# Three graph layers on one core: whose queue requests the rows of x for the residual in the third layer

## The diff under test

The function `load_x` moves from POOL's program to SP's. The bytes, the slots and the semaphores of arrival stay. POOL had it at offset 5 and SP has it at offset 4, as the last stage of its step, behind `store_blocks`; with POOL keeping no other stage of blocks, its program in this layer is the gathers alone. Where `i` is the block, the request waits until block `i - 5` is finished, and on SP it also stands behind the wait of `store_blocks` in the same step (block `i - 3` finished).

```diff
@@ SP @@
+                def load_x(i, u, t, v, w):
+
+                    after(sp, n.out, min(i + 1, BLOCKS - 1) if isinstance(i, int) else i + 1, U)
+                    two_blocks(sp, x, x_in, CIN, i, u, n.x[u // 2])
+
                 def store_blocks(i, u, t, v, w):
...
-                       lambda with_more: [two((10, 8, 10)[l], load_rows), windowed((6, 5, 8)[l] if with_more else WINDOW[l], load_window(window_slots(with_more)), with_more), two(0, store_blocks)],
+                       lambda with_more: [two((10, 8, 10)[l], load_rows), windowed((6, 5, 8)[l] if with_more else WINDOW[l], load_window(window_slots(with_more)), with_more), two(0, store_blocks)] + [two(4, load_x)] * (l == 2),
@@ POOL @@
-                    def load_x(i, u, t, v, w):
-
-
-                        after(pool, n.out, min(i + 1, BLOCKS - 1) if isinstance(i, int) else i + 1, U)
-                        pool.sem_inc(s_gate_pool, 1)
-                        two_blocks(pool, x, x_in, CIN, i, u, n.x[u // 2])
-
-                    return [blocks(5, load_more)] * with_more + [two(5, load_x)] * (l == 2)
+                    return [blocks(5, load_more)] * with_more
```

## The computation

```python
edge_index = jnp.stack([src, dst])
h = jnp.maximum(_layernorm(x), 0.0)
# per layer: agg = mean over incoming edges of h[src]
h = agg @ Wl0.T + bl0 + h @ Wr0.T        # 128 -> 256
h = relu(batch_norm(h, gamma0, beta0))
h = agg @ Wl1.T + bl1 + h @ Wr1.T        # 256 -> 256
h = relu(batch_norm(h, gamma1, beta1))
h = agg @ Wl2.T + bl2 + h @ Wr2.T        # 256 -> 128
return x + log_softmax(h, axis=-1)
```

## Baseline

| what | value |
|---|---|
| median of 3 runs | 3171.28 us (3168.85 to 3175.16) |
| the profiled execution | 3175.07 us, span 3173.4 us |
| PE busy, whole span | 2903.6 us (91%) |
| DVE / ACT / POOL busy, whole span | 2751.3 / 2786.5 / 1103.0 us |
| hardware queue, whole span | 707.54 MB, 71.4% of the 16 DMA engines' time |
| software queue, whole span | 115.88 MB, 13.2% of the 16 DMA engines' time |
| requests of x rows | 195 by POOL, 256.0 KB each |
| steady part of the third layer, 2250 to 3100 us | 86 message stores, 174 requests of x rows, 282 GB/s |

### Profiler output for the unedited kernel

The page is one execution under the profiler, slowest core; times in us unless marked ns, Lnnn a source line. Parts: engine busy times, 40 slices in busy tenths (PEclk is TensorE's granted clock), DMA queues, the critical chain, the costliest instruction groups (busy, mean ns, idle before and its releaser), DMA issues.

```text
span 3173.4 us, 100430 instructions
## 1 busy us (share of the span) xinstructions
PE 2903.6 (91%) x21392; PEld 2712.9 (85%) x21393; DVE 2751.3 (87%) x9676; ACT 2786.5 (88%) x8719; POOL 1103.0 (35%) x1105
## 2 busy tenths in 40 slices
PE   1899999999999799999999999997998988998888
PEld 0677777777777699999999999996998888888888
DVE  3899999999999599999999999996777777777777
ACT  0899999999999599999999999995898988888888
POOL 2322222222220344444444444412343334333331
PEclk8899999999999899999999999998999999999999
DMA  1688888888888588888998899885999999999998
GB/s 40 203 256 257 256 255 260 256 259 255 258 262 255 182 278 279 278 280 278 282 279 280 281 280 281 279 270 160 287 294 277 281 277 280 280 284 278 284 277 258
DMA packets 613212, 824.72 MB, mean 260 GB/s; under 512 B 56870, under 2 KB 384804, under 8 KB 613092
## 3 DMA queue, kind: packets, MB, share of 16 engines
q1 hardware_dynamic: 572164, 707.54, 71.4%
q0 software_dynamic: 40928, 115.88, 13.2%
HBM read 502.24 MB, written 320.96 MB: 259 GB/s over the span
## 4 chain that ended last, share of the span: by engine, by line
PE 54%; DMA 19%; SPq 10%; issue 8%; ACT 4%; DVE 4%; POOL 1%; ACTq 0%; DVEq 0%; POOLq 0%
PE ps_z L770 17%; DMA y<-y_sb 12%; PE ps_t L732 8%; PE ps_z L778 8%; PE ps_z L751 7%; PE ps_z L747 6%; PE ps_m L770 4%; SPq L546 4%; SPq L465 3%; DMA win<-y 3%; DMA rows_in<-z 3%; SPq L547 2%; PE ps_m L732 2%; PE ps_m L778 2%; ACT y_sb L873 1%
## 5 line engine op out<-in xcount | busy, mean ns | idle before, releaser
L861 ACT ACTIVATE n_hT<-ps_t,shift_c,scale_c 128x256 f32<-128x256 f32 x1564 | 836.0, 567 | 161.9 <-PE ps_t L732 158.4
L778 PE MATMUL ps_z<-wT,n_hT 128*128 128x128 f32 (+1 forms) x4692 | 821.8, 312 | 0.2 <-ACT n_hT L861 0.2
L778 PEld LDWEIGHTS ps_z<-wT,n_hT 128*128 128x128 f32 x4692 | 683.4, 193 | 42.4 <-ACT n_hT L861 0.6
L633 POOL DMA_INDIRECT edge_rows<-z,idx_ring x392 | 572.6, 1461 | 241.0 <-POOL idx_ring L629 167.3
L751 PE MATMUL ps_z<-win,sel 128*128 128x256 f32 (+1 forms) x3128 | 648.1, 330 | 0.0
L629 POOL COPY idx_ring<-src_col 128x2 int32 (+1 forms) x294 | 176.0, 599 | 1186.9 <-DVE e_h_rows L1091 515.7
L732 PE MATMUL ps_t<-ident,rows_in 128*128 128x128 f32 x3128 | 476.9, 275 | 86.2 <-DMA rows_in<-z 85.4
L1164 DVE TENSOR_TENSOR acc_sq<-acc_sq,z_sq 128x512 f32<-128x512 f32 (+1 forms) x782 | 529.4, 677 | 6.5 <-ACT z_sq L884 6.1
L882 ACT ACTIVATE z_sb<-ps_z 128x512 f32<-128x512 f32 (+1 forms) x782 | 478.5, 612 | 43.6 <-PE ps_z L770 33.2
L751 PEld LDWEIGHTS ps_z<-win,sel 128*128 128x128 f32 x3128 | 473.7, 192 | 24.6
L884 ACT ACTIVATE z_sq<-ps_z 128x512 f32<-128x512 f32 (+1 forms) x782 | 481.5, 616 | 0.0
(11 more groups left out here) (174 smaller groups left out, 6296.1 us busy)
## 6 DMA issues: line engine op xcount, KB each, us to landing
z<-z_sb SPq DMA_DIRECT2D x390, 512.0 KB
rows_in<-z SPq DMA_DIRECT2D x390, 512.0 KB
win<-y SPq DMA_DIRECT2D x782, 128.5 KB
y<-y_sb SPq DMA_DIRECT2D x196, 257.0 KB, 4.4
rows_in<-in_x SPq DMA_DIRECT2D x195, 256.0 KB
w_raw<-in_x POOLq DMA_DIRECT2D x195, 256.0 KB
out_dram<-z_sb SPq DMA_DIRECT2D x195, 256.0 KB
win<-y SPq DMA_DIRECT2D x391, 64.5 KB
```

The lines of the kernel that those rows point to most:

```text
L633: pool.indirect_dma_start(out=edge_rows[:, u, a * K_IN[l]:(a + 1) * K_IN[l]], out_offset=None, in_=source, in_offset=bass.IndirectOffsetOn ...
L778: mm = pe.matmul(ps[0:q, j * W:(j + 1) * W], r.hT_sb[:, v, c, j, 0:q], wT[:, 2 * l + (kind == "n"), c, 0:W], start=(kind == "e" and j == 0 ...
L861: ins = act.activation(r.hT_sb[:, v, c, :, 0:q], a, ACT.Relu, bias=shift_c[:, l - 1, c:c + 1], scale=scale_c[:, l - 1, c:c + 1], accum_out ...
```

## Measured

The edit cost 0.67% of the run time.

The kernel with the change took 3191.70 us (3188.35 to 3191.93, 4 runs) against 3170.07 us before (3165.05 to 3175.16, 4 runs): a ratio of 1.0067, 95% interval 1.0051 to 1.0083. It is slower by about 21.6 us, which is far less than the 70 us that were forecast; the time lies at the lower edge of the stated range.

What follows compares the result with a forecast made beforehand. The prediction took SP's loop from message store through landing to the next store as the third layer's pace; 0.6 plus 0.2 us a round over about 90 rounds gave +72 us, so 3240 us, 8 times in 10 between 3190 and 3315.

Steps and rivals of the forecast that it cites:

- what two requests cost: SP's loop in the third layer: one added request hides while the message store is under way, the other adds 0.6 us a round.
- a later landing: SP's message store in the third layer stands behind 256 KB of x in its own queue: taken as 0.2 us.
- The forecast's 90 rounds: Third layer: the count of four-block rounds, about 90, over which 0.8 us a round gave +72 us.
- what the freed gathers are worth: POOL's gathers in the third layer may run ahead: worth at most PE's 11.5 us, little while SP sets the pace.
- The bound: The most the earlier gathers in the third layer could save: PE's 11.5 us.
- The second delay: Third layer: x is requested only behind SP's late store of blocks, so the last DVE operation may wait; called possible, no size.

## Afterwards

### Why the prediction was wrong in size

The forecast was 3240 us, +70; measured was +21.6 us, or 0.22 us in a round of four blocks where 0.8 us was forecast. The direction and the engine were right, and two terms of the sum were mis-sized.

**The main cause.** In the third layer SP sets the pace: it issues nine requests in a round of four blocks, in one order, and spends the little time that is left waiting for its own message store to land (0.88 us a round before). The change gives it two requests more, 0.6 us each. That this is what costs time was shown by a kernel that left x with POOL and had SP issue two requests of 512 bytes in a round in their place: it took 3205.54 us against 3156.42 us, +1.53%. Neither the clock (1905 matmuls in 250 us for 1926, at a granted 1.00 for 0.99) nor the bandwidth (274 GB/s for 279) was in the way.

The Trainium skill, page "DMA: Bandwidth & Descriptors", section "Issuing engines are not separate DMA queues", says that issuing from several engines saves only the time on the sequencer, usually small relative to the DMA itself. The runs agree with the first half: what the change lost is sequencer time. On the second half the measurement decides: 0.6 us is small beside a landing of 5.5 us, but not beside 0.88 us of slack a round. The same page of the Trainium skill, section "Issuing engine by pattern", names SP for simple loads; here the measurement decides for POOL, by 0.67%.

**First term missed: what two requests cost.** The forecast counted 0.6 us a round, because one of the two would fall into the time in which the message store is under way and cost nothing, while the other would add in full; and 0.2 us more for a later landing. It took the landing as fixed or growing. One added request of 512 bytes a round cost 0.20 us while the store was under way (+0.61%) and 0.18 us between its landing and the next store (+0.55%): the place hardly matters. SP's wait for the landing shrank in both places, from 0.88 us a round to 0.46 and 0.65 us, so about two thirds of the request's own 0.5 to 0.7 us came back, and neither place was free. Two small requests cost 0.49 us a round, 48 us in all, not 0.8 us and 72 us. The forecast's 90 rounds were also too few: 391 blocks make 98, so its own terms give 78 us. And it read that SP never waits for a finished block; the trace has 0.6 us of that in 850, which changes nothing.

**Second term missed: what the freed gathers are worth.** The forecast allowed at most 11.5 us, and little while SP sets the pace. They were worth about 19 us: with x on SP and POOL made to keep its wait for finished blocks, the kernel was 1.26% slower than the one before, and without that wait 0.67%. The bound was read from PE's wait for gathered rows in the kernel before. But the change itself makes x late and DVE wait for it, and with gathers tied to finished blocks PE's wait for gathered rows rose to 43.4 us. Nor did the gain stay off SP: SP's loads of the window starts, four in a round, took 1.87 us a round with the gathers tied and 1.50 us with them free (1.71 us in the kernel before). The forecast had no such term, and why these loads take longer in one kernel than in another stays open.

**The second delay was real and set no pace.** The forecast said that DVE might wait for x. It did, 244.9 us in 850, the longest wait of PE, DVE and ACT. When x was requested two blocks earlier, with the same number of requests, that wait fell to 7.0 us and the kernel took 1.0079 of the time before, no less than with the change: PE waited 96.5 us for the rows of z instead.

What the sum looks like with measured terms: two requests on SP +48 us, gathers set free -19 us, together +29 us beside the measured 21.6 us. The terms come from different executions, and each ratio is uncertain by 5 to 6 us. No run had two small requests together with freed gathers, so it isn't shown that the two terms add; whether the bytes of x leaving the software queue gave a little too isn't settled.

In SP's own round the change reads much the same: two requests add about 1.2 us, the wait for the landing gives back 0.65 us (0.88 to 0.23 us) and the shorter loads 0.2 us, which leaves about 0.3 us where the round grew by 0.22 us.

### What to carry to other kernels

Count the requests of an in-order requester in one period and compare their time with what it spends waiting, but don't take that waiting for free room. Here SP waited 0.88 us a round, and yet one request of about 0.6 us cost 0.2 us and two cost 0.5 us, though they carried 512 bytes each. A large new wait on a computing engine is not yet a cause; request the data earlier and see whether the time follows or another wait takes its place. When an operation leaves an engine, look at the waits that leave with it: POOL, no longer standing behind finished blocks, gave back about 19 of the 40 us that the move costs without that.

### What the runs showed of the hardware

A request of 512 bytes cost SP as much time as one of 256 KB: from the block store through it to the message store took 1.23 us with one row of x, and 1.25 us with 256 KB. A load of one window start into a register of SP took 262 ns at least and 1137 ns at most in the kernel before, with a median of 272 ns. A message store landed a little sooner in a slower layer: a median of 5.5 us before and 5.2 us with one small request a round added while the store is under way, at 282 and 275 GB/s; that the lower rate is the reason is not shown.
